# Adaptive-norm attention and slot layer: shift row and its matmuls moved ahead of the value tiles, cast loads spread, slots reordered

**Profile.** The page is one execution under the profiler, slowest core; times in us unless marked ns, Lnnn a source line. Parts: engine busy times, 40 slices in busy tenths (PEclk is TensorE's granted clock), DMA queues, the critical chain, the costliest instruction groups (busy, mean ns, idle before and its releaser), DMA issues.

```text
span 1938.1 us, 25576 instructions; the slowest of 8 cores (1910.0 to 1938.1 us)
## 1 busy us (share of the span) xinstructions
PE 1770.2 (91%) x9010; PEld 824.8 (43%) x9010; DVE 1112.3 (57%) x1272; ACT 658.8 (34%) x1021; POOL 459.0 (24%) x302
## 2 busy tenths in 40 slices
PE   3566898488999999999999999999999999999997
PEld 1233344243444444444444444444444444444443
DVE  3356677556556576655446344634463445499992
ACT  1121377643333443430551055105510551212330
POOL 2004356310000000000139013901380138000000
PEclk9888999888888999999999999999999999999999
DMA  9937134589988999836446444644464446688831
GB/s 178 197 112 120 34 110 124 149 194 269 242 205 244 240 224 266 237 127 197 168 169 217 147 163 169 216 148 163 169 210 154 163 169 223 211 273 248 246 100 45
DMA packets 93211, 350.72 MB, mean 181 GB/s; under 512 B 7200, under 2 KB 48544, under 8 KB 75808
## 3 DMA queue, kind: packets, MB, share of 16 engines
q1 hardware_dynamic: 73552, 265.18, 41.6%
q0 software_dynamic: 19536, 83.91, 21.0%
HBM read 300.85 MB, written 94.37 MB: 204 GB/s over the span
## 4 chain that ended last, share of the span: by engine, by line
PE 71%; POOL 4%; DVE 1%; DMA 1%; issue 1%; ACT 0%; DVEq 0%; SPq 0%; POOLq 0%; ACTq 0%
PE bank L1517 20%; PE bank L1608 16%; PE bank L1508 12%; PE bank L1483 11%; PE bank L1651 11%; POOL reg_h L1387 3%; PE bank L1495 1%; DMA rm_rep<-slot_embeds 1%; DVE z_sl L1877 1%; ACT reg_h L2022 0%; POOL reg_a L1373 0%; PE bank L1627 0%; PE bank L1661 0%; POOL xn_fm L1401 0%; DVE reg_a L1749 0%
## 5 line engine op out<-in xcount | busy, mean ns | idle before, releaser
L1483 PE MATMUL bank<-xn_fm,reg_h 128*128 128x512 bf16 x1024 | 247.0, 404 | 10.5 <-ACT reg_h L2022 8.4
L1508 PE MATMUL bank<-reg_a,xn_tm 128*128 128x512 bf16 x1024 | 239.6, 395 | 0.8 <-DVE reg_s L1759 0.8
L1517 PE MATMUL bank<-xn_fm,reg_f 128*128 128x512 bf16 x896 | 199.7, 379 | 1.0 <-DVE reg_s L1759 1.0
L1483 PEld LDWEIGHTS bank<-xn_fm,reg_h 128*128 128x128 bf16 x1024 | 104.9, 103 | 146.5 <-issue 64.9
L1727 DVE TENSOR_REDUCE nmx<-reg_h 128x1 f32<-128x2048 f32 x32 | 73.2, 2286 | 160.8 <-ACT reg_h L2022 160.8
L1508 PEld LDWEIGHTS bank<-reg_a,xn_tm 128*128 128x128 bf16 x1024 | 102.0, 101 | 125.0 <-issue 43.2
L2056 ACT ACTIVATE reg_h<-m_run 128x512 bf16<-128x512 f32 x128 | 80.1, 626 | 204.3 <-DVE m_run L1805 136.3
L2022 ACT ACTIVATE reg_h<-bank,rscale_all 128x512 f32<-128x512 f32 x128 | 86.0, 686 | 165.5 <-PE bank L1483 164.2
L1517 PEld LDWEIGHTS bank<-xn_fm,reg_f 128*128 128x128 bf16 x896 | 87.6, 98 | 107.0 <-issue 1.8
L1373 POOL TENSOR_TENSOR reg_a<-xn_tm 128x2048 bf16<-128x2048 bf16 x16 | 65.1, 4070 | 280.0 <-ACT xn_tm L2056 279.9
L1816 DVE TENSOR_TENSOR m_run<-m_run,bank 128x512 f32<-128x512 f32 x64 | 44.0, 688 | 137.7 <-PE bank L1517 137.7
(11 more groups left out here) (254 smaller groups left out, 2972.6 us busy)
## 6 DMA issues: line engine op xcount, KB each, us to landing
L_sp<-reg_h SPq DMA_DIRECT2D x32, 1024.0 KB, 12.2
reg_f<-w_s SPq DMA_DIRECT2D x16, 1792.0 KB, 8.0
xr<-x SPq DMA_DIRECT2D x32, 512.0 KB, 4.5
reg_f<-w POOLq DMA_DIRECT2D x32, 512.0 KB, 12.3
reg_f<-w_s SPq DMA_DIRECT2D x8, 2048.0 KB, 9.3
xn_tm<-L_sp SPq DMA_DIRECT2D x16, 1024.0 KB, 14.6
reg_a<-L_sp SPq DMA_DIRECT2D x16, 1024.0 KB, 10.3
rm_rep<-slot_embeds SPq DMA_DIRECT2D x28, 512.0 KB, 13.2
```

The lines of the kernel that those rows point to most:

```text
L1483: mm = e.matmul(bank[nb][:, 0:512], se_g[(i // 4) % 2][:, c:c + 128], xn_fm[:, j * N + nb * 512:j * N + (nb + 1) * 512], start=(j == 0), s ...
L1508: mm = e.matmul(bank[6 + n % 2][:, 0:512], xn_tm[:, nt * D + dt * 128:nt * D + (dt + 1) * 128], a_tm[q % 2][:, nt * 512:(nt + 1) * 512], s ...
L1517: mm = e.matmul(bank[bk][:, 0:512], lhs1(u, g_ % 2, pr, kk), rhs1[pr][:, kk * 512:(kk + 1) * 512], start=(first and kk == 0), stop=(kk == ...
```

**Starting point.**

| | before |
|---|---|
| time, median of 3 (lowest to highest) | 1923.57 us (1922.81 to 1925.15) |
| profiled execution: its own time, and its span | 1939.62 us, 1938.1 us |
| spans of the 8 cores in it | 1910.0 to 1938.1 us |
| PE, DVE, ACT, POOL busy share of the span | 91%, 57%, 34%, 24% |
| PE busy in the stretch 80 to 100 us | 5.58 of 20 us |
| PE busy in the stretch 180 to 200 us | 12.43 of 20 us |
| PE busy in the stretch 280 to 300 us | 19.84 of 20 us |
| PE busy in the stretch 380 to 400 us | 8.23 of 20 us |

**Task.**

```python
h = _layernorm(x) * (1 + ca) + sa                      # ca, sa, ga, cb, sb, gb from silu(c) @ wmod
q, k, v = split_heads(h @ w_qkv)                       # 8 heads of 128
q_phi, k_phi = elu(q @ proj) + 1, elu(k @ proj) + 1    # 64 features
s = einsum(q_phi, window_of_7(k_phi))
out = einsum(s, window_of_7(v)) / (s.sum(-1) + 1e-08)
x = x + ga * (out @ w_out + b_out)
h = _layernorm(x) * (1 + cb) + sb
xn = rms_norm(h)
logits = xn @ slots_normed.T                           # 8 * 512 slots, then a soft mixture of
x = x + gb * soft_moe(xn, logits, w1, w2)              # slots through gelu(. @ w1) @ w2
```

**Change tried.** The shift's modulation weight is loaded before the value weight, and the shift row is computed before the first value tile; every value eviction adds it. The x tiles 2 and 3 are issued after the third piece of the value weight. The key, query and gate weights are loaded in halves, each released by a count of normalized tiles. The transposes of tile i + 2 stand behind value tile i, in place of tile i + 3. In the slots, the denominator product of the first half stands first, the rest is reordered, both reciprocals are one instruction, the modulated rows have three buffers in place of two (and their input two in place of one), and the last transposes come one slot later, with 23 slots in place of 22.

```diff
-NS = 22
+NS = 23
...
-BVI = 6
...
+    keys = [("bv", 0), ("bv", 1)]
...
-        a_t = ah[:, 0:D]
-        h_t = [ah[:, D:2 * D], ah[:, 2 * D:3 * D]]
+        a_t = [ah[:, 0:D], ga_row[:]]
+        h_t = [ah[:, D:2 * D], ah[:, 2 * D:3 * D], bv_row[:]]
...
-                for n in range(4):
-                    e.dma_start(xr[n][:], dr["x"][n * 128:(n + 1) * 128, :]
-                                ).then_inc(xr_in[n], 16)
-                e.wait_ge(wv_in[3], 16)
-                for n in range(4, NT + 4):
-                    e.wait_ge(n_ok, n - 3)
+                for n in range(NT + 4):
+                    if n == 2:
+                        e.wait_ge(wv_in[2], 16)
+                    if n >= 4:
+                        e.wait_ge(n_ok, n - 3)
                     t = n % NT
                     e.dma_start(xr[n % 4][:], dr["x"][t * 128:(t + 1) * 128, :]
                                 ).then_inc(xr_in[n % 4], 16)
-                    if n == 8:
+                    if n == 15:
...
-                for p in range(4):
-                    e.dma_start(wv_raw[:, p * 2048:(p + 1) * 2048],
-                                dr["wv"][:, p * 2048:(p + 1) * 2048]).then_inc(wv_in[p], 16)
                 for h in range(2):
                     e.dma_start(sa_w[:, h * 4096:(h + 1) * 4096], dr["wmod"][0, h]
                                 ).then_inc(sa_in[h], 16)
                 for p in range(4):
-                    e.dma_start(wkT[:, p * 2048:(p + 1) * 2048],
-                                dr["wkT"][:, p * 2048:(p + 1) * 2048]).then_inc(wk_in, 16)
-
-                def add_bias(i):
-                    if i == 0:
-                        e.wait_ge(g_ev, G_NO[("bv", 1)] + 1)
-                    e.tensor_tensor(v_at(i, 0, D), v_at(i, 0, D), bv_row[:], ALU.add
-                                    ).then_inc(vb_ok, 1)
+                    e.dma_start(wv_raw[:, p * 2048:(p + 1) * 2048],
+                                dr["wv"][:, p * 2048:(p + 1) * 2048]).then_inc(wv_in[p], 16)
+                def load_half(dst, src, h, done):
+                    for p in (2 * h, 2 * h + 1):
+                        e.dma_start(dst[:, p * 2048:(p + 1) * 2048],
+                                    dr[src][:, p * 2048:(p + 1) * 2048]).then_inc(done, 16)
+
+                def load_gate(h):
+                    e.dma_start(ga_w[h], dr["wmod"][2, h].rearrange("p (k n) -> p k n", n=1024)
+                                ).then_inc(ga_in[h], 16)
...
+                def scale_rows(s):
                     t = s - 4
                     e.wait_ge(rs_okf, s - 3)
                     e.wait_ge(a_ok, t + 1)
+                    if t >= 3:
+                        e.wait_ge(xn_ok, t - 2)
+                        e.wait_ge(sqh_ok, t - 2)
+                    e.tensor_scalar(h_t[t % 3], a_t[t % 2], rs[:, 2 * s:2 * s + 1], 1.0,
+                                    ALU.mult, ALU.mult).then_inc(ar_ok, 1)
...
+                    e.tensor_tensor(h_t[t % 3], h_t[t % 3], sbr, ALU.add).then_inc(h_ok, 1)
...
-                e.wait_ge(col_mm, 1)
-                for p in range(4):
-                    e.dma_start(wqT[:, p * 2048:(p + 1) * 2048],
-                                dr["wqT"][:, p * 2048:(p + 1) * 2048]).then_inc(wq_in, 16)
                 for h in range(2):
-                    e.dma_start(ga_w[h], dr["wmod"][2, h].rearrange("p (k n) -> p k n", n=1024)
-                                ).then_inc(ga_in[h], 16)
+                    e.wait_ge(n_ok, 6 + 2 * h)
+                    load_half(wkT, "wkT", h, wk_in)
+                for h in range(2):
+                    e.wait_ge(n_ok, 10 + 2 * h)
+                    if h == 0:
+                        e.wait_ge(col_mm, 1)
+                    load_half(wqT, "wqT", h, wq_in)
+                for h in range(2):
+                    e.wait_ge(n_ok, 13 + 2 * h)
+                    load_gate(h)
...
-                for i in range(BVI + 1):
-                    add_bias(i)
...
-                    if s >= 6:
-                        to_xn(s)
                     for b, u in units[1:]:
                         phi_min(b, u)
-                    if 0 <= s - 4 < TL:
-                        modulate(s)
                     if s < 3:
                         fold_out(5 + s)
+                    if 0 <= s - 4 < TL:
+                        scale_rows(s)
+                    if 6 <= s < NS - 1:
+                        to_xn(s)
+                    if 0 <= s - 4 < TL:
+                        shift_rows(s)
...
-                turn_n(2)
                 e.wait_ge(proj_in, 16)
+                col_mod(sa_w, sa_in, fb[6])
+                e.wait_ge(sa_ok, 1)
+                value_shift(0)
+                value_shift(1)
                 for i in range(NA):
                     values(i)
-                    if i + 3 < NT:
-                        turn_n(i + 3)
-                    if i == BVI - 1:
-                        col_mod(sa_w, sa_in, fb[6])
-                    if i == BVI:
-                        e.wait_ge(sa_ok, 1)
-                        value_shift(0)
-                        value_shift(1)
...
-                    for b, u in qk_at(s):
-                        qk(b, u)
+                    units = qk_at(s)
+                    attends = 1 <= s <= NA
+                    projects = 3 <= s < 3 + NT
+                    if attends:
+                        denom(s - 1, 0)
                     if s < NA:
                         scores(s)
-                    if 1 <= s <= NA:
-                        denom(s - 1, 0)
+                    if attends:
                         weighted(s - 1)
-                    if 3 <= s < 3 + NT:
+                        denom(s - 1, 1)
+                    if units:
+                        qk(*units[0])
+                    if projects:
                         project(s - 3, 0)
-                    if 1 <= s <= NA:
-                        denom(s - 1, 1)
-                    if 3 <= s < 3 + NT:
+                    if s >= 7:
+                        turn_xn(s - 7)
+                    for b, u in units[1:]:
+                        qk(b, u)
+                    if projects:
                         project(s - 3, 1)
                     if s == 3:
                         for k in (2, 3):
                             row_mod(("cs", k), cs_w[k], cs_in[k], 32)
-                    if s >= 6:
-                        turn_xn(s - 6)
...
-                    if i <= BVI:
-                        e.tensor_copy(dst, fb[no % 3][:, 0:512]).then_inc(g_ev, 1)
-                    else:
-                        e.tensor_tensor(dst, fb[no % 3][:, 0:512],
-                                        bv_row[:, half * 512:(half + 1) * 512], ALU.add
-                                        ).then_inc(g_ev, 1)
+                    e.tensor_tensor(dst, fb[no % 3][:, 0:512],
+                                    bv_row[:, half * 512:(half + 1) * 512], ALU.add
+                                    ).then_inc(g_ev, 1)
...
+                e.wait_ge(col_mm, 2)
+                e.tensor_copy(sa_rep.rearrange("p (k o) -> p k o", o=128),
+                              fb[6][:, 0:8].unsqueeze(2).broadcast_to([128, DJ, 128])
+                              ).then_inc(sa_ok, 1)
...
+                for half in range(2):
+                    shift_evict(half)
+                e.wait_ge(g_ev, 2)
...
+                def z_inv(i):
+                    e.wait_ge(x_ev, X_NO[("z", i, 1)] + 1)
+                    rz = rz_f[:].rearrange("p (a b) -> p a b", a=2)[:, :, 0:4 * nq(i)]
+                    e.activation(rz, rz, AF.Exp, scale=-1.0).then_inc(rz_okf, 1)
 
                 root1(0)
                 root1(1)
@@ -1047,10 +1049,9 @@
                 root1(2)
                 evict_n(1)
                 root1(3)
-                evict_n(2)
                 for i in range(NA):
-                    if i + 3 < NT:
-                        evict_n(i + 3)
+                    if i + 2 < NT:
+                        evict_n(i + 2)
```

More of the change, by code:

```diff
@@ L70, in _g_order @@
 def _g_order():
-    keys = []
+    keys = [("bv", 0), ("bv", 1)]
     for i in range(NA):
         keys += [("v", i, 0), ("v", i, 1)]
-        if i == BVI:
-            keys += [("bv", 0), ("bv", 1)]
     keys += [("qk", 0, u) for u in range(8)] + [("ga", 0), ("ga", 1), ("cs", 0), ("cs", 1)]
     for s in range(NS):
-        keys += [("qk", b, u) for b, u in qk_at(s)]
+        units = [("qk", b, u) for b, u in qk_at(s)]
+        keys += units[:1]
         if 3 <= s < 3 + NT:
-            keys += [("p", s - 3, 0), ("p", s - 3, 1)]
+            keys.append(("p", s - 3, 0))
+        keys += units[1:]
+        if 3 <= s < 3 + NT:
+            keys.append(("p", s - 3, 1))
         if s == 3:
@@ L97, in _x_order @@
             keys += [("z", s - 1, 0), ("z", s - 1, 1)]
-        if s >= 6:
-            keys.append(("t", s - 6))
+        if s >= 7:
+            keys.append(("t", s - 7))
     return {k: i for i, k in enumerate(keys)}
@@ L306, in build @@
```

(96 more changed lines are left out.)

21 lines of the change are left out of this document (3 added, 18 removed).

**Outcome.** The edit saved 2.4% of the run time.

The kernel went from 1923.19 us to 1875.7 us (medians of 4 runs each; ratio 0.9755, 95% interval 0.9735 to 0.9776), 47.5 us less. The forecast was 1886 us with 1864 to 1909 us around it.

A forecast was written before the change was run, and what follows sets the result against it. Up to about 170 us, the order of data arrival and tile normalization binds, not TensorE. Waits of 57 us less the later start give about 40 us: 1923.6 - 40 - 3 (slots) + 5 (given back) = 1886 us, range 1864 to 1909.

The forecast's parts named there:

- The transposes' waits: Value tiles: transposes stand behind evictions that precede their input on VectorE; 24 us, some 2.2 us a tile, mostly goes.
- The GpSimd adds: Before the slots: first query and key products wait 13.4 us for GpSimd's shift-row adds to seven tiles; this wait is removed.
- The late x tile: Value tiles: x tiles queue behind the cast loads, one tile arrives late; 19.3 us of transposes' waits removed.
- The later start: Before the first value tile: 12 us for shift weight plus some 5 us for held x tiles and shift product.
- The 12 us for 2 MB of shift weight: Load queue before the value tiles: at about 6 us a MB, shift weight loaded ahead costs 12 us.
- the 5 us for the held x tiles and the shift product: Before the first value: holding x tiles 2 and 3 and running the shift product there add some 5 us.
- The value stage: Value tiles: the transposes' waits, 43.1 us in 12 times including the late tile, mostly go.
- The slots: Attention slots: third buffer and earlier scaling cut waits on GpSimd's rows, one more slot gives some back; 3 us gain.
- The 5 us that later stages were to give back: After the front: the slots' loads and the clock after idle stretches give back some 5 us of the gain.
- The way to a slower time: Paced weights late at folds delay x tiles, slots cost 2 us more each; near 1935 us, chance of slower 0.08.

**Why the prediction was right, and where its steps missed.**

The main cause of the gain is that TensorE no longer stands idle in the value tiles. On core 5 it waited 49.9 us there before and 0.4 us after, and the value tiles took 71.3 instead of 133.8 us. Their start, 32.9 us later, took half of this back, and a stop of 13.4 us ahead of the attention slots went as well. With only the transposes put back from tile i + 2 to tile i + 3 behind value tile i the changed kernel took 1898.9 instead of 1875.7 us, 23.2 us more. With only the shift row's adds for seven tiles put back on GpSimd it took 1891.3 us, 15.6 us more. These two amounts are what each move is worth beside the others, not shares of the 47.5 us.

- **The transposes' waits, forecast at some 24 us: right.** They were 13 waits of at most 1.8 us, 23.1 us in all, when put back. The step took them to be independent of the loads, and that missed: on the kernel before, the same move alone let the second block start only 13.4 us earlier, since TensorE then waited 28.2 instead of 19.7 us for one late x tile and 8.5 us more for weights and evictions. The full value needs the late tile mended beside it.
- **The GpSimd adds, forecast at 13.4 us: right in mechanism, slightly too small.** With the adds put back the stop came back as 13.5 us, and the stretch from the first query and key product to the first projection took 15.7 us longer. The granted clock fell to 0.50, 1.2 GHz, in the stop, and was 0.86 in the ten microseconds that start 0.8 us after it; the matmuls behind the stop took an estimated 1.6 us longer for it. The Trainium skill, on the page "TensorE: Matmul & The Clock Gate", section "What's actually happening", has the array at 1.2 GHz after idling and at 2.4 GHz after sustained work; the trace agrees, with 0.50 in the stop of 13.5 us. In the changed kernel the adds cost nothing: the eviction with an add takes 0.69 us, as did the plain copy.
- **The late x tile, forecast at 19.3 us and blamed on the cast loads: size right, cause incomplete.** The late tile was tile 9, the first one issued behind seven constant loads on SyncE's queue. Moving only those constants behind tile 15 gave the kernel before 18.3 us. In the changed kernel moving them back cost nothing, and unpacing the cast loads cost 6.8 us with no wait for x over 4.9 us in the value tiles. So with either of the two moves the changed kernel is free of this stop. Not shown is that it would come back with both undone, or that pacing alone would have removed it from the kernel before. The Trainium skill, "Trainium Kernel Development and Optimization", section "Key Constraints", says that transfers issued from SyncE's, ScalarE's and GpSimd's queues run on the same 16 DMA engines and interleave. The trace agrees: on the kernel before with the constants moved, x tiles took 11.0 us (median) to land from 60 to 110 us, with cast loads on GpSimd's queue, and 4.9 us over the whole kernel. With the constants in their old place they took 29.3 us in that stretch.
- **The later start, forecast at 17 us: mis-sized, it was 32.9 us.** The 12 us for 2 MB of shift weight were right: the last piece of the value weight was scaled 12.6 us later. The term that failed is the 5 us for the held x tiles and the shift product, which measured some 20 us. Half of it is x tile 2, held to the third weight piece, which stands on VectorE's list ahead of everything that prepares the first value tile: issuing tiles 2 and 3 at the start let value tiles begin at 55.0 instead of 65.4 us, and all that follows 10.4 us earlier. The other 10 us are the shift product, which needs the whole value weight, while value tile 0 had started before with the last piece still to come.
- **The value stage, forecast to lose 43 us of waits: it lost 62.5 us** (133.8 to 71.3 us). On core 5 the waits that went were 49.5 us, as the forecast counted them only from 50 us on and 5.9 us lay ahead of that. Some 7 us are the column and shift products that left this stage for the start. The value matmuls took 5.8 us less: 403 ns each became 379 ns, as some had run at 1.2 GHz for 634 ns behind the stops. In the changed kernel none on six of the eight cores took over 380 ns. The forecast had neither of these two terms.
- **The slots, forecast at 3 us of gain: within noise.** The gain between first projection and last transpose was 1.6 us, and with the old slots the changed kernel took 1876.8 us. The wait for GpSimd's rows, from which the gain was to come, stayed (17.9 and 18.3 us); what shrank was the wait for the reciprocals' buffer, 12.2 to 2.6 us, and one more slot follows.
- **The 5 us that later stages were to give back: wrong.** The second block began 45.9 us earlier and its expert part 47.4 us earlier; nothing was given back.
- **The way to a slower time, paced weights late at the folds: it did not happen.** TensorE waited 0.4 us in the value tiles of core 5, among which the folds stand.

So the time came out 10 us better than forecast. The value stage gave 19 us more and the start cost 16 us more, and that these two errors nearly cancelled was luck; most of the rest is the 5 us that were never given back.

**What to carry to other kernels.**

An engine that works in program order waits for everything that stands ahead of its input on the producer's list: look at what the producer does between its last ready point and the input, and place the consumer one stage later. A group of small loads issued while the DMA engines are busy was paid here by the load right behind it, 18.3 us; put constants where nothing urgent follows, and test the two moves, of the constants and of the large loads, each alone. When an x tile is held back to free the DMA engines, check what its consumers stand in front of, here the whole preparation of the first value tile, 10.4 us. A forecast that counts waits should count the same stretch that it forecasts, and add what the clock loses behind them.

**What the runs showed of the hardware that had not been expected.**

The x tile behind seven constant loads came into use 38.2 us after its issue, while GpSimd's queue moved 5.29 MB of cast loads (60 to 110 us), but the same constants cost no measurable time with the loads paced (0.9760 and 0.9755 of before). Their last load of 512 KB landed in 40.8 us in the one case and in 4.1 us in the other. Seven GpSimd adds of 128 x 1024 bfloat16 took 2.1 us each, while VectorE added the same row in evictions of 128 x 512 at 0.69 us, the time of a plain copy.
